# A graph network's source scan: row-by-row steps against flat scans by feature on one Trainium2 core

**Profile.** How to read it: one execution, slowest core, us unless ns; L and a number is a source line. 1 busy time by engine, 2 the same in 40 slices (tenths; PEclk the granted TensorE clock), 3 DMA queues, 4 the chain that set the end, 5 groups by cost and what they waited for, 6 DMA issues and landing times.

```text
span 12028.5 us, 67046 instructions
## 1 busy us (share of the span) xinstructions
PE 2319.5 (19%) x14202; PEld 2017.0 (17%) x14202; DVE 4914.9 (41%) x18483; ACT 1143.2 (10%) x3986; POOL 7189.0 (60%) x6880
## 2 busy tenths in 40 slices
PE   8755555555520041000000010000000200000000
PEld 7644444444420030000000010000000100000000
DVE  9744444444469831222222122222221454454445
ACT  0133333333310010000000000000000000000000
POOL 1555555555530116777777557777776577777775
PEclk7755555555555565555555555555555555555555
DMA  5122222222247601111111111111111122222221
GB/s 206 34 53 53 52 51 53 53 53 53 53 145 272 219 20 46 46 48 46 48 46 48 33 43 48 46 48 46 48 47 36 31 56 57 58 56 56 58 56 37
DMA packets 541220, 768.57 MB, mean 64 GB/s; under 512 B 328408, under 2 KB 341632, under 8 KB 527600
## 3 DMA queue, kind: packets, MB, share of 16 engines
q1 hardware_dynamic: 321008, 509.44, 12.7%
q0 software_dynamic: 219904, 255.88, 10.5%
HBM read 352.03 MB, written 412.82 MB: 64 GB/s over the span
## 4 chain that ended last, share of the span: by engine, by line
POOL 31%; issue 19%; DVE 18%; another core or an unknown queue 14%; PE 13%; ACT 3%; DMA 1%; SPq 1%; DVEq 0%; POOLq 0%; ACTq 0%
POOL arena_a L576 30%; DVE arena_a L1391 5%; PE bank L748 4%; PE bank L741 3%; DVE arena_a L1079 2%; DVE arena_a L1074 2%; PE bank L729 2%; PE bank L705 2%; DVE arena_a L1352 1%; ACT arena_b L664 1%; DVE arena_b L926 1%; PE bank L727 1%; ACT arena_b L650 1%; ACT arena_b L657 1%
## 5 line engine op out<-in xcount | busy, mean ns | idle before, releaser
L576 POOL DMA_INDIRECT arena_a<-table_c,decay x3136 | 3284.1, 1047 | 1432.8 <-issue 1050.8
L527 POOL DMA_INDIRECT by_src<-arena_b,idx_blk x1568 | 1552.5, 990 | 1495.9 <-ACT arena_b L657 1017.9
L1265 DVE SCALAR_TENSOR_TENSOR arena_a<-arena_a,same_dst 128x64 f32<-128x64 f32 x3134 | 892.7, 285 | 3447.3 <-DVE arena_a L1265 2665.7
L576 POOL DMA_INDIRECT arena_a<-table_at,decay x1568 | 1657.4, 1057 | 562.5 <-issue 474.1
L772 PE MATMUL bank<-ident,chunk_end 128*64 128x128 f32 (+2 forms) x8 | 2.7, 442 | 6709.2 <-DVEq L847 6709.2
L772 PEld LDWEIGHTS bank<-ident,chunk_end 128*64 128x64 f32 (+2 forms) x8 | 1.4, 239 | 6709.8 <-DVEq L847 6709.8
L975 DVE SCALAR_TENSOR_TENSOR arena_b<-bank,src_f,before 128x128 bf16<-128x128 f32 x1568 | 542.4, 346 | 1347.0 <-remote 1117.4
L748 PE MATMUL bank<-arena_b 98*128 98x128 f32 x3136 | 1043.4, 433 | 0.0
L741 PE MATMUL bank<-arena_b 128*98 128x128 bf16 x1568 | 525.5, 335 | 1391.6 <-ACT arena_b L664 857.1
L748 PEld LDWEIGHTS bank<-arena_b 98*128 98x128 f32 x3136 | 773.8, 303 | 0.0
L1391 DVE SCALAR_TENSOR_TENSOR arena_a<-arena_a,same_dst 128x68 f32<-128x68 f32 x1568 | 455.4, 290 | 468.1 <-DVE arena_a L1391 321.3
(11 more groups left out here) (256 smaller groups left out, 5368.4 us busy)
## 6 DMA issues: line engine op xcount, KB each, us to landing
states_src<-arena_a SPq DMA_DIRECT2D x98, 1024.0 KB
states_c<-arena_a SPq DMA_DIRECT2D x196, 512.0 KB
hrows<-by_src SPq DMA_DIRECT2D x98, 776.0 KB, 6.1
states_at<-arena_a SPq DMA_DIRECT2D x98, 576.0 KB
x_at_start<-arena_a SPq DMA_DIRECT2D x7, 7168.0 KB, 49.8
arena_a<-x_at_start SPq DMA_DIRECT2D x98, 512.0 KB, 3.7
arena_a<-table_c,decay POOLq DMA_INDIRECT x3136
arena_b<-in_a SPq DMA_DIRECT2D x98, 256.0 KB
```

What stands on the lines that cost most here:

```text
L527: pool.indirect_dma_start(out=by_src, out_offset=AT(ap=idx_blk[r][:, k:k + 1], axis=0), in_=rows[r][:, k, :], in_offset=None)\
L576: pool.indirect_dma_start(out=gb[r][:, k * w:(k + 1) * w], out_offset=None, in_=table[g], in_offset=AT(ap=src_i[:, n * J + k:n * J + k + 1 ...
L1265: ins = v.scalar_tensor_tensor(out=st[h][:, k * D:(k + 1) * D], in0=old, scalar=same_dst[:, e:e + 1], in1=gb[r][:, k * D:(k + 1) * D], op0 ...
```

**Starting point.**

| quantity | before |
|---|---|
| median of 3 runs | 12021.17 us (12018.34 to 12039.06) |
| profiled execution | 12030.32 us |
| its span in the profile | 12028.5 us |
| busy: PE, DVE, ACT, POOL | 19%, 41%, 10%, 60% |
| source stage, 3490 to 4090 us: DVE busy | 592.23 of 600 us |
| source stage: ACT, POOL, PE busy | 0 |
| source stage: DMA engines' mean busy share, rate | 0.77, 273 GB/s |

**Computes.**

```python
# layer 0: sum by source of weighted rows of the destination
out = segment_sum(exp(-edge_weight)[:, None] * x[dst], src, 12500)
# layer 1: sum, maximum and mean by source of 32 edge features, then an MLP
seg_sum = segment_sum(edge_attr_32, src, 12500)
seg_max = segment_max(edge_attr_32, src, 12500)
cnt = segment_sum(ones, src, 12500)
h = concat([seg_sum, where(cnt > 0, seg_max, 0), seg_sum / maximum(cnt, 1), u[batch]], axis=1)
out = relu(h @ W1 + b1) @ W2 + b2
# layer 2: two graph convolutions; layer 3: attention over edges
```

**Modification.** Each block is turned so that the 16 edges of one feature lie side by side, behind one slot that holds the value carried from the block before (J + 1 = 17 slots per feature). ScalarE does this turn with copies, for the sums (96 features) and for the maxima (32 features). GpSimd copies the 16 masks to all 96 features and the 16 caps to all 32. VectorE then runs one scan over all sums and one over all maxima; the first slot has mask 0 (cap: a huge negative number), which starts each feature anew with its carried value. VectorE copies the last column of each result into the first slot of the next block, and ScalarE turns the results back into rows of 128 columns, which are stored from four buffers. The masks and caps get four buffers each, the scan's own tiles two. The loops of the stage are written out instead of rolled.

```diff
+            pool.wait_ge(s("scan_begun"), 1)
+            for n in range(NBLK):
+                r, h = n % R, n % 2
+                pool.wait_ge(s("masks"), n + 1)
+                if n >= 2:
+                    pool.wait_ge(s("maxed"), n - 1)
+                pool.tensor_copy(by_feature("same", h)[:, :, 1:J + 1], bf(mask_blk[:, r, :], D + E32))
+                pool.tensor_copy(by_feature("caps", h)[:, :, 1:J + 1], bf(cap_blk[:, r, :], E32))\
+                    .then_inc(s("spread"), 1)
...
+            def turned_in(n):
+                r, h = n % R, n % 2
+                act.wait_ge(s(f"tb_in{r}"), 16 * (n // R + 1))
+                if n >= 2:
+                    act.wait_ge(s("maxed"), n - 1)
+                act.activation(by_feature("to_sum", h)[:, :, 1:J + 1],
+                               tb[r][:, :, 0:D + E32].rearrange("p j f -> p f j"), ACT.Copy)
+                act.activation(by_feature("to_max", h)[:, :, 1:J + 1],
+                               tb[r][:, :, D:D + E32].rearrange("p j f -> p f j"), ACT.Copy).then_inc(s("turned_in"), 1)
+
+            def turned_out(n):
+                r, h = n % R, n % 2
+                to = ss[r].rearrange("p (j w) -> p j w", w=W01)
+                if n >= R:
+                    act.wait_ge(s(f"states_out{r}"), 16 * (n // R))
+                act.wait_ge(s("summed"), n + 1)
+                act.activation(to[:, :, 0:D + E32], by_feature("summed", h)[:, :, 1:J + 1].rearrange("p f j -> p j f"),
+                               ACT.Copy)
+                act.wait_ge(s("maxed"), n + 1)
+                act.activation(to[:, :, D + E32:W01], by_feature("maxed", h)[:, :, 1:J + 1].rearrange("p f j -> p j f"),
+                               ACT.Copy).then_inc(s("state"), 1)
+
+            act.wait_ge(s("scan_begun"), 1)
+            turned_in(0)
+            for n in range(NBLK):
+                if n + 1 < NBLK:
+                    turned_in(n + 1)
+                turned_out(n)
...
-                        xk = c2.done(v.scalar_tensor_tensor(out=new[:, 0:WS], in0=old[:, 0:WS],
-                                                            scalar=mask_blk[:, q, k:k + 1],
-                                                            in1=tb[h][:, k, 0:WS], op0=ALU.mult, op1=ALU.add))
-                        if k:
-                            v.wait_ge(c2.sem, c2.value(mk))
-                        ins = v.scalar_tensor_tensor(out=new[:, WS:W01], in0=old[:, WS:W01],
-                                                     scalar=cap_blk[:, q, k:k + 1],
-                                                     in1=tb[h][:, k, D:WS], op0=ALU.min, op1=ALU.max)
...
+            def same_src(n, before_block):
+
+                ids, r = tb[n % R][:, :, TW - 1], n % R
+                step(v.tensor_tensor(mask_blk[:, r, 0:1], ids[:, 0:1], before_block, ALU.is_equal))
+                return step(v.tensor_tensor(mask_blk[:, r, 1:J], ids[:, 1:J], ids[:, 0:J - 1], ALU.is_equal))
+
+            def caps(n, last):
+
+                r = n % R
+                if last:
+                    v.tensor_scalar(cap_blk[:, r, :], cap_blk[:, r, :], HUGE, None, ALU.mult).then_inc(s("masks"), 1)
+                    return steps[0]
+                return step(v.tensor_scalar(cap_blk[:, r, :], mask_blk[:, r, :], 2.0, -1.0, ALU.mult, ALU.add))
...
+            for n in range(NBLK):
+                r, h = n % R, n % 2
+                if n + 1 < NBLK:
+                    v.wait_ge(s(f"tb_in{(n + 1) % R}"), 16 * ((n + 1) // R + 1))
+                    made = same_src(n + 1, tb[r][:, J - 1, TW - 1:TW])
+                v.wait_ge(s("turned_in"), n + 1)
+                v.wait_ge(s("spread"), n + 1)
+                if n >= 2:
+                    v.wait_ge(s("state"), n - 1)
+                if n:
+                    v.wait_ge(s("v_src"), carried)
+                v.tensor_tensor_scan(scan[f"summed{h}"], scan[f"same{h}"], scan[f"to_sum{h}"], 0.0,
+                                     ALU.mult, ALU.add).then_inc(s("summed"), 1)
+                if n + 1 < NBLK:
+                    v.wait_ge(s("v_src"), made)
+                    made = caps(n + 1, False)
+                v.tensor_tensor_scan(scan[f"maxed{h}"], scan[f"caps{h}"], scan[f"to_max{h}"], -HUGE,
+                                     ALU.min, ALU.max).then_inc(s("maxed"), 1)
+                if n + 1 < NBLK:
+                    v.wait_ge(s("v_src"), made)
+                    caps(n + 1, True)
+                    v.wait_ge(s("summed"), n + 1)
+                    step(v.tensor_copy(by_feature("to_sum", 1 - h)[:, :, 0:1], by_feature("summed", h)[:, :, J:J + 1]))
+                    v.wait_ge(s("maxed"), n + 1)
+                    carried = step(v.tensor_copy(by_feature("to_max", 1 - h)[:, :, 0:1],
+                                                 by_feature("maxed", h)[:, :, J:J + 1]))
```

More of the change, by code:

```diff
@@ L60 @@
 ORDER = dict.fromkeys(ADDED, PASSES)
-ORDER.update(dict.fromkeys((*(f"gathered{r}" for r in range(R)), "table", "table_out", "chain"),
+ORDER.update(dict.fromkeys((*(f"gathered{r}" for r in range(R)), "table", "table_out", "chain", "stored0", "stored1"),
                            CONVS))
@@ L237, in program @@
         first_adst = sb("first_adst", [P, HEADS])
-        mask_blk = sb("mask_blk", [P, 2, J])
-        cap_blk = sb("cap_blk", [P, 2, J])
+        mask_blk = sb("mask_blk", [P, R, J])
+        cap_blk = sb("cap_blk", [P, R, J])
         idx_blk = [sb(f"idx_blk{r}", [P, J], i32) for r in range(R)]
@@ L294, in program, with by_feature @@
         gb = [late[f"g{r}"] for r in range(R)]
+        scan = carve(arena_a, [*((f"ss{r}", J * W01) for r in range(R)), *((f"{w}{h}", E32 * (J + 1)) for w in
+                               ("maxed", "caps", "to_max") for h in range(2))])
+        scan.update(carve(arena_b, [(f"{w}{h}", (D + E32) * (J + 1)) for w in ("summed", "same", "to_sum")
+                                    for h in range(2)]))
+        ss = [scan[f"ss{r}"] for r in range(R)]
+        def by_feature(name, h):
+            return scan[f"{name}{h}"].rearrange("p (f j) -> p f j", j=J + 1)
         msk = [late[f"msk{h}"] for h in range(2)]
@@ L419, in _, with load @@
             sp.dma_start(edge_ends[1:P, 0:1], by_v[0:P - 1, L * TW - 1:L * TW], allow_slow_non_contiguous=True).then_inc(s("edge_ends_in"), 16)
[L421 to L444, removed]
+            def load(n):
+                if n >= R:
+                    sp.wait_ge(s("turned_in"), n - R + 1)
+                    sp.wait_ge(s("masks"), n - R + 2)
+                sp.dma_start(tb[n % R].rearrange("p j f -> p (j f)"),
+                             by_v[:, n * (J * TW):(n + 1) * (J * TW)]).then_inc(s(f"tb_in{n % R}"), 16)
+            for n in range(R - 1):
+                load(n)
+            for n in range(NBLK):
+                if n + R - 1 < NBLK:
+                    load(n + R - 1)
+                sp.wait_ge(s("state"), n + 1)
+                sp.dma_start(rows_of(states["src"], W01)[:, n * (J * W01):(n + 1) * (J * W01)],
+                             ss[n % R]).then_inc(s(f"states_out{n % R}"), 16)
             def store(i, h, g, w):
@@ L531, in node_states @@
             def node_states(g, w, o):
-                for h in range(2):
-                    pool.wait_ge(s(f"stored{h}"), upto(g, f"stored{h}") + 16 * NB)
+                if g == "src":
+                    for r in range(R):
+                        pool.wait_ge(s(f"states_out{r}"), 16 * (TURNS + (r < REST)))
+                else:
+                    for h in range(2):
+                        pool.wait_ge(s(f"stored{h}"), upto(g, f"stored{h}") + 16 * NB)
                 pool.indirect_dma_start(out=fix_rows[:, 0:w], out_offset=None, in_=states[g],
@@ L1023, in _ @@
             link(v.memset(chunk_end[:, D + E32:W01], -HUGE))
-            c2 = Steps(s("v_src"), R * (4 + 2 * J - 1))
             WS = D + E32
[L1027 to L1037, removed]
@@ L1039, in _ @@
-            v.wait_ge(s("tb_in0"), 16)
[L1040 to L1056, removed]
-                        if k:
[L1058 to L1073, removed]
-                        xk = c2.done(v.scalar_tensor_tensor(out=new[:, 0:WS], in0=old[:, 0:WS],
-                                                            scalar=mask_blk[:, q, k:k + 1],
-                                                            in1=tb[h][:, k, 0:WS], op0=ALU.mult, op1=ALU.add))
-                        if k:
-                            v.wait_ge(c2.sem, c2.value(mk))
-                        ins = v.scalar_tensor_tensor(out=new[:, WS:W01], in0=old[:, WS:W01],
-                                                     scalar=cap_blk[:, q, k:k + 1],
-                                                     in1=tb[h][:, k, D:WS], op0=ALU.min, op1=ALU.max)
[L1082 to L1086, removed]
@@ L1088, in _, with step @@
-            turns(v, body, NB * 2 // R)
-            body(NB * 2 // R, 2)
+            steps = [0]
+            def step(ins):
+                steps[0] += 1
```

(25 more changed lines are left out.)

**Effect.** Change in run time: +0.74%.

The changed kernel takes 12123.29 us (median of 8 runs, 12101.58 to 12133.64), the kernel before 12032.15 us beside it (8 runs, 12013.19 to 12040.99). The ratio is 1.0074, 95% interval [1.0063, 1.0085]: slower by about 0.0074 x 12032 = 89 us.

What follows compares the result with a forecast made beforehand. VectorE and GpSimd in turn were taken to bound the source stage: 4.93 + 1.95 + 0.5 = 7.4 us a block, 0.64 us more, times 98 = 63 us; with 6 us for ends, 12021 + 69 = 12090 us, range 12045 to 12250 us.

Steps and rivals of the forecast that it cites:

- Scans of 3.62 + 1.31 us: Source stage, VectorE: two flat scans a block of 1632 and 544 elements at 2.12 ns each, 4.93 us together.
- GpSimd and VectorE take turns, because the masks come late: Source stage: GpSimd spreads block n+1's masks only after block n's second scan, and the next scan waits; 7.4 us a block.
- the spread 2.13 us for 1.95 us: Source stage, GpSimd: writing 2048 elements of masks and caps a block, estimated at 1.95 us from a fill.
- the small operations and handovers: Source stage: last cap operation, two mask comparisons and handovers add about 0.5 us a block.
- ScalarE's 4.2 us are hidden beside the period: Source stage, ScalarE: moving 4096 elements a block takes about 4.2 us, hidden beside the 7.4 us period.
- its ends, the first spread and the last turn back: Ends of the source stage: the first spread and last turn back add some 6 us once.
- The way to the other side: Source stage: GpSimd spreads while VectorE scans, period 5.5 us, kernel about 11905 us; chance of faster 0.08.

**Why the prediction was right in its time and wrong in one step.**

The forecast was 12090 us (12045 to 12250), slower; measured were 12123 us against 12032 us, 89 us more where 69 us had been forecast. The main cause of the slowdown: the turned copies and the spread of the masks cost more on ScalarE and GpSimd than the flat scans save on VectorE. The source stage ran at 6.76 us a block, all of it VectorE's steps, and now runs at 7.60 us. The two scans need only 3.56 + 1.28 = 4.84 us, but ScalarE's four copies fill all of the 7.60 us and set the pace; behind them stands a second loop of 7.165 us, the scans and GpSimd's spread (2.13 us) in turn, also slower than before.

- **Scans of 3.62 + 1.31 us.** Right: 3.56 and 1.28 us, (3558 - 1284) / 1088 = 2.09 ns an element. The two-input steps of the kernel before took 314 ns for 96 elements and 246 ns for 32, (314 - 246) / 64 = 1.06 ns an element. The Trainium skill, DVE: opcode table, instruction layouts, handler registers and perf-mode slots, under "6. Datapath and trigger behaviour", says that the built-in scan runs at half throughput; the trace agrees, with 2.09 ns against 1.06 ns an element.
- **GpSimd and VectorE take turns, because the masks come late.** Right as a loop, and its length was 7.165 us where 7.4 us was forecast: the scans took 4.84 us for 4.93 us, the spread 2.13 us for 1.95 us, and the small operations and handovers about 0.2 us for 0.5 us, as the mask comparisons run beside the spread and not ahead of it. The loop shows in the first blocks, and with ScalarE reading side by side the whole stage ran at 7.16 us and the kernel took 1.0034 of the time before, [1.0022, 1.0045], about 41 us more. It accounts for (7.165 - 6.76) x 98 = 40 us of the 89 us.
- **ScalarE's 4.2 us are hidden beside the period.** This is the step that failed. The 4.2 us were worked out from an instruction on neighbouring elements; these copies take steps of 97 or 17 elements in what they read, and cost 7.6 us a block, so they are not hidden but are the longest loop. With reads side by side the durations of the four were 1.47 + 0.61 + 1.48 + 0.62 = 4.2 us, just the forecast. With the reads side by side and the steps in the writes they filled 7.16 us, so the steps cost on either side. The excess over the other loop, 7.597 - 7.165 = 0.43 us a block, is another 42 us. That leaves about 3 us of the stage's 85 us, where some 6 us had been forecast for its ends, the first spread and the last turn back. For the steps the Trainium skill, SBUF — State Buffer, under "Door 1: The DMA port swizzle", says that SBUF is read in lines of 16 bytes and that an access which goes to a new line pays; with steps of 68 and 388 bytes every element here is on a line of its own, and 2.8 us in place of 1.4 us agrees with it.
- **The way to the other side: if GpSimd spreads while VectorE scans, 5.5 us a block and 11905 us, 116 us less than before.** The size was about right and the condition incomplete. With masks one block early alone the kernel took 1.0065 of the time before, no gain beyond the interval. With side-by-side reads on ScalarE as well it took 1.0015, with the loads also earlier 1.0013 [1.0003, 1.0022], at 6.86 us a block. Only when GpSimd filled with constants and so no longer read SBUF did the stage reach 5.28 us and the kernel 0.9885 [0.9868, 0.9901] of the time before, 11893 us against 12041 us. That kernel computes other values; no kernel that computes the right values was faster than the one before. So order isn't enough: the copies on GpSimd and the scans on VectorE exclude each other. In the kernel with the loads earlier a 0.15 us comparison lasted 1.45 us beside one copy, and a 0.64 us copy lasted 4.04 us beside a scan; with fills in place of copies both went. The Trainium skill, SBUF — State Buffer, under "Who interferes with whom", says that a VectorE instruction with two SBUF inputs contends with a GpSimd instruction that reads SBUF, and not with one that only writes; the runs agree on both halves.

That the forecast time came out close is in part luck. The 69 us came from the loop of VectorE and GpSimd alone, forecast somewhat too long (7.4 us for 7.165 us, 23 us too much); the loop that really set the pace, ScalarE's, added 42 us that the sum did not have. The two misses partly cancel because the two loops have nearly the same length. For the same reason curing either one alone leaves the stage slower than before, and with both cured the exclusion of copies and scans still holds it at 6.86 us.

**What to carry to other kernels.**

When work is moved to engines that stood idle, add up a round for each of them from rows with the same access pattern, steps between elements included, before calling it hidden; the engine with the longest round sets the pace, even if it starts with a lead. Look for loops of nearly equal length: a cure of the longer one gains only the difference between the two (7.60 to 7.16 us here), and a cure of the shorter one alone gains next to nothing (7.60 to 7.55 us). Work given to GpSimd next to two-input instructions of VectorE was parallel here only when it didn't read SBUF.

**What the runs showed of the hardware.**

- From start to start, a ScalarE copy of 128x1536 f32 takes 1.37 us with reads side by side, 2.8 to 2.9 us with steps of 68 or 388 bytes in the read, and 2.7 us with steps in the write.
- The exclusion of GpSimd's copies and VectorE's scans works both ways: either can be the one that is held (4.03 us for a copy of 0.64 us, 3.97 us for a scan of 3.56 us). In both cases the copy's recorded start is 0.08 to 0.09 us before the scan's, so the recorded starts don't tell which one will be held; what decides it stays open. In the changed kernel it cost nothing, since the held mask comparison (median 1.454 us) fell into a time in which VectorE waits anyway.
- At 5.28 us a block VectorE was busy for 199.87 of 200 us and the DMA engines 0.97 at 346 GB/s (3500 to 3700 us, the kernel with fills). So faster engines would probably gain little more in this stage, as the same bytes would meet the DMA engines as the next limit; this was not tried.
